# Four-image convolution-attention kernel: score steps of the last image reordered, one tile attended between router and experts

## The diff under test

The list `STEPS` fixes the order of all score steps of the last image: early steps of heads 0 and 1, late of head 0, late of head 1, early of head 2, late of head 2, early of head 3, late of head 3. So 18 early steps stand ahead of the units, and the 9 early steps of heads 2 and 3 stand in units 1 and 3, two to a product from the fourth on. VectorE takes 10 maxima instead of 18 before it attends tile 7. The row of the next head is formed at the end of the even unit instead of early in the odd one, and kept at product 1 of the odd unit (m == 1) instead of product 4 (only the last image has rows kept inside units). In the turn before, tile 5 of image 3 is attended between the router and the experts of image 2 instead of after both.

```diff
+ORDER = ((1, 0), (1, 1), (0, 0), (0, 1), (1, 2), (0, 2), (1, 3), (0, 3))
+STEPS = [(early, h, i) for early, h in ORDER for i in range(EARLY_STEPS if early else LATE_STEPS)]
+STEP_OF = {step: n for n, step in enumerate(STEPS)}
...
-                    if row is not None and m == 4:
+                    if row is not None and m == 1:
                         keep_row(c, row)
...
-                early = n < NH * EARLY_STEPS
-                h, i = divmod(n, EARLY_STEPS) if early else divmod(n - NH * EARLY_STEPS, LATE_STEPS)
+                early, h, i = STEPS[n]
+                rows = len([1 for before, _, _ in STEPS[:n] if not before]) // LATE_STEPS
...
-                if not early and i == 0 and h:
-                    hold(pe, s["row_kept"], 3 * NH + h + 1, s["pe_mark"])
+                if i == 0 and rows:
+                    hold(pe, s["row_kept"], 3 * NH + rows + 1, s["pe_mark"])
...
-                late_scores(0, 20)
+                late_scores(0, 12)
                 late_project(1)
-                late_scores(20, 21)
                 late_output(1)
-                late_scores(21, 27)
+                late_scores(12, 17)
                 late_turn(1)
-                late_scores(27, 29)
+                late_scores(17, 18)
                 late_queries(1)
-                late_scores(29, 33)
                 late_parts(1)
                 late_stack(1, 0)
                 late_stack(1, 1)
-                late_scores(33, A + 3)
+                late_scores(A, A + 3)
...
-            NEXT_SCORES = [(0, 1), (2,), (3,), (4,), (5,), (6,)] + [()] * 10
+            NEXT_SCORES = [[(0, h + 1, i) for i in steps] for h in range(NH - 1)
+                           for steps in [(0, 1), (2,), (3,), (4,), (5,), (6,)] + [()] * 10]
+            for h in range(NH - 2):
+                for m, steps in ((3, (0, 1)), (4, (2, 3)), (5, (4, 5)), (6, (6, 7)), (7, (8,))):
+                    NEXT_SCORES[h * 2 * T + T + m] = [(1, h + 2, i) for i in steps]
...
-                        if not apart and h < NH - 1 and (hf, m) == (1, 1):
+                        if not apart and h < NH - 1 and (hf, m) == (0, T - 1):
                             maxima_row(c, h + 1)
...
-                heads(2, 3, 1)
+                for h in range(NH):
+                    maxima(2, h)
+                    attend(3, 1 + h)
+                routed = route(2)
                 attend(3, 5)
+                experts(2, *routed)
                 finish_sum(3, 6)
...
-                late_maxima(0, 18)
+                late_maxima(0, 10)
                 attend(3, 7)
```

More of the change, by code:

```diff
@@ L1062, in late_score @@
             def late_score(n):
-                early = n < NH * EARLY_STEPS
-                h, i = divmod(n, EARLY_STEPS) if early else divmod(n - NH * EARLY_STEPS, LATE_STEPS)
-                if n in (0, NH * EARLY_STEPS):
+                early, h, i = STEPS[n]
+                rows = len([1 for before, _, _ in STEPS[:n] if not before]) // LATE_STEPS
+                if n in (0, STEP_OF[0, 0, 0]):
                     hold(pe, s["stack_kept"], 3 * (STACKS - 1) + (NH if early else NH + 1), s["pe_mark"])
                     hold(pe, s["kstack_kept"], 3 + (NH if early else NH + 1), s["pe_mark"])
-                if not early and i == 0 and h:
-                    hold(pe, s["row_kept"], 3 * NH + h + 1, s["pe_mark"])
+                if i == 0 and rows:
+                    hold(pe, s["row_kept"], 3 * NH + rows + 1, s["pe_mark"])
                 if n >= 2:
@@ L1094, in late_image @@
             def late_image():
-                A = NH * EARLY_STEPS
+                A = STEP_OF[0, 0, 0]
                 late_project(0)
@@ L1175, in attention @@
                         if not apart and h < NH - 1:
-                            for i in NEXT_SCORES[hf * T + m]:
-                                late_score(NH * EARLY_STEPS + (h + 1) * LATE_STEPS + i)
+                            for step in NEXT_SCORES[u * T + m]:
+                                late_score(STEP_OF[step])
                         hold(pe, s["probs_ready"], c * (UNITS * T) + u * T + m + 1, s["pe_mark"])
@@ L1658, in late_row @@
             def late_row(h):
-                dve.wait_ge(s["max_ready"], 3 * NH * 2 * T + NH * EARLY_STEPS + h * LATE_STEPS + LATE_STEPS)
+                dve.wait_ge(s["max_ready"], 3 * NH * 2 * T + STEP_OF[0, h, LATE_STEPS - 1] + 1)
                 mx, left = small[:, 0:8], small[:, 8:16]
@@ L1754, in tail @@
             def tail():
-                A = NH * EARLY_STEPS
-                late_maxima(18, 21)
+                A = STEP_OF[0, 0, 0]
+                late_maxima(10, 12)
                 late_mean(1)
-                late_maxima(21, 23)
+                late_maxima(12, 14)
                 late_variance(1)
-                late_maxima(23, 25)
+                late_maxima(14, 15)
                 late_scale(1)
-                late_maxima(25, 30)
-                late_parts(1, (30, 31))
-                late_maxima(31, 33)
+                late_maxima(15, 17)
+                late_parts(1, (17, 18))
                 late_keys(1, 0)
                 late_keys(1, 1)
-                late_maxima(33, A + 4)
+                late_maxima(A, A + 4)
                 late_keys(1, 2)
@@ L1771, in tail @@
                 late_row(0)
-                for h in range(1, NH):
-                    late_maxima(A + h * LATE_STEPS, A + (h + 1) * LATE_STEPS)
-                    late_row(h)
+                for early, h in ORDER[ORDER.index((0, 0)) + 1:]:
+                    first = STEP_OF[early, h, 0]
+                    late_maxima(first, first + (EARLY_STEPS if early else LATE_STEPS))
+                    if not early:
+                        late_row(h)
                 routed = route(3)
```

## The program it belongs to

```python
x = x + _L0_conv_ref(_gn(x), ...)             # neighbours gathered, softmax over 9 per group, weighted sum
t = _to_tokens(x)
# self-attention: 4 heads of 16 channels, n = 1024 tokens
q, k, v = (qkv[0], qkv[1], qkv[2])
scores = jnp.einsum('bhnd,bhmd->bhnm', q, k) * scale
att = jax.nn.softmax(scores, axis=-1)
out = jnp.einsum('bhnm,bhmd->bhnd', att, v)
...
# router and experts
router_probs = jax.nn.softmax(x @ router_w + router_b, axis=-1)
top_p, top_i = jax.lax.top_k(router_probs, K)
expert_out = jnp.einsum('bnd,edc->bnec', x, expert_w) + expert_b
```

## Where the time went without the edit

| What | Before |
|---|---|
| median of 3 runs | 1606.58 us (1602.32 to 1607.02) |
| profiled execution, own time | 1601.91 us |
| its span | 1600.1 us |
| mean granted TensorE clock | 0.787 |
| busy: PE, DVE, ACT, POOL | 69%, 55%, 28%, 65% |
| granted clock, 1440 to 1460 and 1460 to 1480 us | 0.50, 0.50 |
| granted clock, 1480 to 1500 and 1500 to 1520 us | 0.59, 0.74 |
| granted clock, 1520 to 1540 and 1540 to 1560 us | 1.00, 1.00 |
| extra query rows of head 0 kept (L562) | at 1491.58 us |

### Profiler output for the unedited kernel

The page is one execution under the profiler, slowest core; times in us unless marked ns, Lnnn a source line. Parts: engine busy times, 40 slices in busy tenths (PEclk is TensorE's granted clock), DMA queues, the critical chain, the costliest instruction groups (busy, mean ns, idle before and its releaser), DMA issues.

```text
span 1600.1 us, 14912 instructions
## 1 busy us (share of the span) xinstructions
PE 1108.7 (69%) x5214; PEld 542.4 (34%) x5229; DVE 874.5 (55%) x1351; ACT 452.6 (28%) x727; POOL 1037.8 (65%) x1080
## 2 busy tenths in 40 slices
PE   3877877867748557666657866877766667565887
PEld 1526444543334423222333321533432213241213
DVE  5325468256644547552755762566566553768415
ACT  2323312222113123223134323222143223031461
POOL 7077777777777777777777777746777777770000
PEclk9978887968868857878676887778787778585697
DMA  4113222322222312222211211212212211210000
GB/s 144 53 59 118 56 60 56 96 74 60 62 52 65 111 51 55 55 55 55 61 53 55 55 55 55 59 35 51 58 52 55 56 55 53 61 53 0 0 1 7
DMA packets 69891, 90.64 MB, mean 57 GB/s; under 512 B 46401, under 2 KB 47425, under 8 KB 69569
## 3 DMA queue, kind: packets, MB, share of 16 engines
q0 software_dynamic: 33792, 69.27, 15.8%
q1 hardware_dynamic: 10880, 17.31, 3.1%
q10 hardware_dynamic: 25152, 3.15, 1.3%
HBM read 76.56 MB, written 13.11 MB: 56 GB/s over the span
## 4 chain that ended last, share of the span: by engine, by line
POOL 46%; PE 19%; issue 17%; DVE 13%; ACT 3%; DMA 2%; POOLq 0%; SPq 0%; ACTq 0%; DVEq 0%
POOL arena L373 46%; PE desk L772 2%; PE PA L891 2%; PE PB L1140 2%; PE PC L1181 1%; PE PB L905 1%; DVE arena L1460 1%; DVE arena L1439 1%; DVE arena L1442 1%; PE PD L879 1%; PE PA L1085 1%; DVE arena L1582 1%; ACT arena L571 1%; PE PE L879 1%; DVE arena L1403 1%
## 5 line engine op out<-in xcount | busy, mean ns | idle before, releaser
L373 POOL DMA_INDIRECT arena<-neighbourhoods,arena x1056 | 1007.9, 954 | 394.5 <-issue 366.6
L772 PE MATMUL desk<-arena,const 128*128 128x256 f32 x558 | 163.6, 426 | 75.6 <-DVE arena L1460 68.6
L1181 PE MATMUL PC<-arena 99*128 99x512 bf16 x256 | 115.0, 502 | 107.0 <-ACT arena L571 89.9
L571 ACT ACTIVATE arena<-PC 128x512 f32<-128x512 f32 x256 | 142.1, 597 | 106.9 <-PE PC L1181 105.9
L1521 DVE TENSOR_REDUCE pmax<-PA 128x1 f32<-128x512 f32 x192 | 124.8, 690 | 76.8 <-PE PA L990 76.8
L772 PEld LDWEIGHTS desk<-arena,const 128*128 128x128 f32 x558 | 118.9, 218 | 106.0 <-issue 86.2
L1439 DVE TENSOR_TENSOR arena<-arena,desk 128x2304 f32<-128x2304 f32 x32 | 81.7, 2554 | 111.2 <-DMA arena<-neighbourhoods,arena 109.4
L1403 DVE TENSOR_TENSOR arena<-PA,arena 128x1024 f32<-128x1024 f32 x48 | 58.8, 1225 | 113.1 <-PE PC L891 103.2
L1181 PEld LDWEIGHTS PC<-arena 99*128 99x128 bf16 x256 | 22.7, 102 | 243.6 <-issue 242.3
L891 PE MATMUL PA<-arena 32*128 32x512 f32 x192 | 65.2, 759 | 44.0 <-DVE arena L1403 38.0
L1140 PE MATMUL PB<-arena 128*32 128x512 f32 x512 | 89.1, 782 | 6.7 <-ACT ov L557 6.2
(11 more groups left out here) (311 smaller groups left out, 1660.7 us busy)
## 6 DMA issues: line engine op xcount, KB each, us to landing
arena<-neighbourhoods,arena POOLq DMA_INDIRECT x1056
neighbourhoods<-arena SPq DMA_DIRECT2D x8, 1280.0 KB, 5.4
arena<-taps_in SPq DMA_DIRECT2D x1, 2768.0 KB, 11.8
whole_entries<-arena ACTq DMA_DIRECT2D x12, 128.0 KB, 2.5
arena<-whole_entries ACTq DMA_DIRECT2D x24, 64.0 KB, 2.5
const<-consts_in SPq DMA_DIRECT2D x1, 1084.0 KB, 9.5
y_out<-arena SPq DMA_DIRECT2D x4, 256.0 KB, 2.6
arena<-select_in SPq DMA_DIRECT2D x1, 768.0 KB, 13.2
```

Of the source, the lines that this page charges most:

```text
L373: pool.indirect_dma_start(out=nbr[:, h, j, :], out_offset=None, in_=tables[b], in_offset=bass.IndirectOffsetOnAxis(ap=slot[:, h, j:j + 1], ...
L571: act.activation(PT[:, (u * T + m) % RING, :], t_bank[m % 2], ACT.Exp).then_inc(s["probs_ready"], 1)
L772: last = pe.matmul(sdesk, cst("ident"), prod.rearrange("p (g j c) -> p g j c", g=G, j=K2)[:, :, k, :], start=(k == 0), stop=(k == K2 - 1))
L1181: pe.matmul(t_bank[m % 2], ks[0:KS + 3, k:k + P], qs[0:KS + 3, q:q + 512], start=True, stop=True)\
```

## On the chip

New time over old: 0.994, so faster.

| | Before | After |
|---|---|---|
| median | 1604.03 us, 20 runs (1600.96 to 1613.53) | 1594.46 us, 20 runs (1591.79 to 1604.87) |
| ratio after to before | | 0.994, 95% interval 0.9924 to 0.9956 |
| profiled execution, own time and span | 1601.91 and 1600.1 us | 1597.51 and 1595.7 us |
| mean granted TensorE clock | 0.787 | 0.793 |

The account below looks back on a forecast made before the run. Until about 1440 us GpSimd's gathers bound the kernel, then VectorE and the chain through tile 7, then the units. -8.6 - 3.6 + 2.5 + 3.9 = -5.8 us from 1606.6 us gave 1600 us, range 1593 to 1605.

Parts of the forecast that it names:

- Tile 7 starts when its gather has landed, 8.6 us earlier: At tile 7: with ten maxima and tile 5's sum moved, VectorE is free by about 1438 us; all 8.6 us gained.
- Moving tile 5 does not touch the stream of gathers: On GpSimd until about 1440 us: gathers issue without a pause, as tile 5's list is filled early enough either way.
- Half of the ten maxima's 7.4 us between tile 7 and the row of head 0, 3.6 us: Between tile 7 and head 0's row: ten fewer maxima, 7.4 us of VectorE work; half, 3.6 us, estimated gained.
- 2.5 us for the nine steps of unit 3: In unit 3: VectorE needs 6.7 us for nine steps, at five products taking about 4.3; 2.5 us lost.
- 3.9 us for the nine steps of unit 1, because the clock is at its lower level there: In unit 1: at the lower clock a step costs TensorE about 0.43 us; 3.9 us lost for nine.
- the place of the rows: In the units: the forecast had no term for moving the rows, counting only the deferred steps there.
- Nothing was forecast behind the units: Behind the units: the forecast's sum had no term for this stretch.

## Looking back

### Why the prediction was right, and where its steps missed

The prediction was 1600 us with 1593 to 1605, faster; 1594.46 us came. The direction and the main mechanism held: fewer maxima ahead of the units gain more than the deferred steps cost inside them. The size was short, as a gain of 5.8 us was added up and the medians differ by 9.6 us, and the median of three runs that it started from, 1606.58 us, lay 2.55 us above that of 20 runs. Several terms came out near their figure for another reason than the one given.

The main cause of the gain is that fewer score maxima stand ahead of the units: VectorE takes 18 fewer in that part, eight of them ahead of tile 7 and ten behind it. The time from the last gather's issue to the row of head 0 fell by 13.0 us, from 53.59 to 40.59 us. With the 18 steps put back ahead of the units and all else as in the kernel after, 10.5 us of that were lost again and 7.04 us came back in the units, so deferring them is worth 3.49 us net. That is the largest of three terms, which sum to 8.16 us; moving tile 5 and moving the row are the others. The remaining 2.5 us of the 13.0 come from attending tile 5 earlier: with it alone put back, tile 7 started 5.30 us behind the last issue instead of 2.83.

Point by point:

- **Tile 7 starts when its gather has landed, 8.6 us earlier.** The size was right, 8.32 us earlier against the last gather; the reason was not quite. VectorE was to be free about when the last gather is issued, but the last of its ten maxima began 1.52 us behind that issue (1443.27 and 1441.75 us), and VectorE went on into tile 7 without idling. Its own work still set the start; that it ended within about 0.2 us of the time at which tile 4 could start behind its gather (2.83 and 2.62 us behind the issue) is luck. With all 18 maxima ahead of tile 7, it started 5.84 us later again, so eight maxima account for that part at 0.73 us each, and tile 5's move for the other 2.5 us. A maximum itself is busy for 690 ns on the page of the kernel before (L1521, 128x512). The Trainium skill, page "VectorE: DVE Perf Modes", section on the TRN2 errata, gives a float32 `tensor_tensor` add of N elements as (N + 151) / 0.96 ns, 691 ns for 512; the maxima are another operation, a reduction of 512 elements, and their 690 ns agree with it.
- **Moving tile 5 does not touch the stream of gathers.** This missed by a little: the last tile's 32 gathers took 39.93 us before and 39.04 us after, and 39.41 us with tile 5 alone put back. Why is not shown.
- **Half of the ten maxima's 7.4 us between tile 7 and the row of head 0, 3.6 us.** The direction was right, the size too small: 4.68 us. "Half" was a guess; the runs show a curve. The stretch took 37.79 us with no early maximum in it, 37.76 us with eight, 41.50 us with 17, 42.44 us with 18 (before), 48.30 us with 26. The first eight lie wholly in VectorE's waits for the chain; the last nine cost 6.80 us, 0.76 us each, their full work. The longest waits that were still left beside eight maxima, in the kernel after:

```profile
DVE arena L1633 <- ACT arena L627: 1.8, 1, 1.8
DVE arena L1644 <- PE PC L1060: 1.4, 1, 1.4
DVE arena L1602 <- PE PB L1015: 1.1, 1, 1.1
```

  (who waited for whom: us in total, times, longest; VectorE, 1440 to 1485 us.) With no maximum in the stretch these three were 3.0, 1.4 and 2.3 us.
- **2.5 us for the nine steps of unit 3.** The net of 2.26 us (8.32 to 10.58) looks right, but two errors cancelled: nine steps cost about 3.6 us there, and the unit lost 1.33 us because the row is no longer formed and kept inside it. VectorE took 6.6 us for the nine, as forecast (6.7); why they lengthen the unit by more than 2.5 us is not shown.
- **3.9 us for the nine steps of unit 1, because the clock is at its lower level there.** The size was nearly right by luck: with these steps taken out again, the stretch of the units was 3.46 us shorter. The reason was wrong. The steps began at 1495.20 us, when the clock had risen (0.76 from 1490 to 1500 us, which puts the rise at 1494.8, and 1.00 in the next 10 us), and TensorE waited for VectorE between them, as in unit 3, where nine cost 3.6 us. Units 0 and 1 together grew by 1.23 us only, 17.63 to 18.86 us, as the row's move and the earlier clock took off the rest.
- **One step that failed is missing from the sum: the place of the rows.** The prediction took units without deferred steps to be as before. With all steps in their old places and only the rows moved, the units took 64.96 us; with the rows put back as well, 69.34 us, to the hundredth the figure of before. So the move of the rows saved 4.38 us in the units, and the deferred steps cost 7.04 us where 6.4 us were forecast. Of the 4.38 us, 2.15 are in units 3 and 5 at the upper level in both kernels; in the other 2.2 the clock has a part, as it rose about 10 us into the units instead of 16 to 17.
- **Nothing was forecast behind the units.** That stretch was 2.18 us longer, with the granted clock at 0.81 from 1550 to 1560 us and 0.85 from 1560 to 1570 us, where the kernel before had 1.00 in both. Putting the rows back gave 2.3 us back.

The account in one line, each term measured as a difference between two kernels: tile 5 attended earlier and eight maxima taken behind tile 7 instead of ahead of it, without deferral and with the old rows, gave 2.62 us (162.11 to 159.49); moving the rows gave 2.05 us more (to 157.44); deferring 18 steps gave 3.49 us more (to 153.95). Tile 5 put back alone, with the steps deferred, cost 2.57 us, so the first term is, as far as that carries over, nearly all tile 5's: with 26 maxima behind tile 7 the two together gain 8.31 us up to its start, of which the eight maxima account for 5.84, and lose 5.84 us in the next stretch. With the 18 steps deferred, taking eight fewer ahead of tile 7 is worth 2.73 us (156.68 to 153.95). These terms sum to 8.16 us; with the shorter run of the last 32 gathers it is 9.05 us. The medians put the whole at 9.6 us, with an interval of about 7 to 12 us.

### What to carry to other kernels

Work beside a latency chain is free until it fills the engine's waits, and costs its full time beyond that. Here, behind tile 7, eight reductions were free and the last nine of 26 cost 0.76 us each, so move out what lies beyond the bend and leave the rest. Deferring half was as good as all: with only head 3's nine steps deferred the stretches sum to 154.22 us against 153.95 us, as head 2's nine steps save 3.74 us ahead of the units and cost 3.46 us in them. Price a small edit that travels with the main one by itself: moving the row to another place in the units saved 4.4 us there, more than half of the 7.0 us that the deferred steps cost, and 2.05 us net of the longer stretch behind. When a forecast term is confirmed by a net number, look whether it is the sum of two.

### What the runs showed of the hardware

- The granted clock depends on how the work is ordered in ways that were not foreseen. It rose 16 to 17 us into the units in both kernels with the old place of the rows, about 10 us in with the new place, with or without steps in unit 1, and 4.3 us in where the early maxima had all been taken ahead of tile 7. Each is one trace of one kernel. Why it comes at those moments stays open: the runs show the level and not what asks for it.
- The stretch behind the units came in two lengths. It took 39.03 to 39.35 us in three kernels and 41.32 to 41.38 us in the five where the clock rose about 10 us into the units. Whether the one follows from the other was not tested.
- Thirty filler products placed ahead of TensorE's wait for tile 7 lifted the clock to its upper level, and it was at 0.50 again after 7.04 us without work and in the sparse chain behind. The Trainium skill, page "TensorE: Matmul & The Clock Gate", part 1, says that the throttled state is the default and activity releases it. This run agrees, and the release ahead of an idle stretch was worth nothing here: no stretch changed by more than 0.04 us.
- The time of one kernel spread over 13 us from run to run on one core. In the profiled executions the last gather's issue lay anywhere from 1436.08 to 1441.81 us with nearly the same work ahead of it. Traces are best compared from a common event near the change.
